# Cross attention of a decoder layer: mask tiles of the next query block turned straight into place, and the output projection split into single tiles

## The chip, the cores and the metric

The kernel runs on one core of one Trainium2 chip. The metric is the device time of one execution in microseconds. PE is TensorE, PEld its weight loads, DVE is VectorE, ACT is ScalarE, POOL is GpSimd and SP the engine that issues most DMAs.

## The reference, cut to what matters

One decoder layer with 2048 tokens of width 256: causal self attention with one head, cross attention with 16 heads of width 16 to 1601 context rows under a dense mask, then a block with causal attention (16 heads) and 16 experts. The change is in the cross attention alone:

```python
x = x + _L0_xattn_ref(ctx_1024, ctx_1024, _layernorm(x), mask, Wq, bq, Wk, bk, Wv, bv, Wo, bo)
# in _L0_xattn_ref
logits = jnp.einsum('bhqd,bhkd->bhqk', qh, kh) / jnp.sqrt(DEPTH)
logits = logits + mask * NEG_INF_SCALE      # mask: 2048 x 1601, NEG_INF_SCALE = -1e9
attn = jax.nn.softmax(logits, axis=-1)
out = jnp.einsum('bhqk,bhkd->bhqd', attn, vh)
return out.transpose(0, 2, 1, 3).reshape(B, Sq, D_MODEL) @ Wo + bo
```

## The kernel before, in words

The cross attention is stage `B` of class `HeadsStage` (`masked` is true for it; stage `C`, the causal attention, uses the same class with `masked` false). Queries are cut into four blocks `qb` of 512, heads into four groups `g` of four, so there are 16 **blocks** `(qb, g)`, numbered 0 to 15. The "fourth blocks" are those with g = 3 that another `qb` follows: 3, 7 and 11. Keys are cut into 13 tiles (`KC`) of 128 rows, the last of 65. A block has one **slot** for each key tile, 208 slots in all; slot k of a block works on key tile k. All engines walk the same list, `program()` and `steps(slot)` (lines 489 to 537), and each takes from it the steps that are its own, in that order.

Per slot there are, in this order: scores with keys as rows for the four heads (steps `chunk`), the mask addition, exponentials (`probs`), and the product with the values (`values`, two slots behind). VectorE adds the mask for two heads (line 842, one a slot), GpSimd for the other two after ScalarE has copied their scores (lines 759 and 966). In between stand the `score` steps: for the next block, scores with queries as rows, 800 keys wide, are written by TensorE and read by VectorE, which adds the row mask and takes the minimum (line 819). 32 of them belong to a block, two or three to a slot. SP loads the row mask for them in halves (line 1037) into two buffers, each as soon as the score that used the buffer last is done.

Everything that isn't `chunk` or `values` goes through two PSUM **units** of two banks (`y_bank`), taken in turn by `y_claim`: scores, mask turns, the shifts of the next block's queries (slot 10), the turned attention output (`heads`, slot 3 of the next block, read by VectorE), its transpose (`headsT`, slot 4 after a block with g = 3) and the output projection (`project`, slot 5). A unit can be written again only when its last reader has freed it.

The additions at lines 842 and 966 need the mask with keys as rows. SP loads a mask tile into one of two stage buffers (`load_stage`, line 1043, two tiles ahead), TensorE turns it (line 643) and ScalarE evacuates it (line 747). For `qb` 0 the tiles go straight to their places (`mask_turned`, line 606) in the first slots. For later `qb` a turn stands in every third slot from slot 13 of the stage on (`turn_in`, line 477), 39 in all; ScalarE writes them to one buffer, `turned_stage`, SP copies that to DRAM (`mask2T`, line 1055), and in the fourth block SP copies each tile back to its place two slots after its last use (line 1066). ScalarE waits for the previous copy out before it overwrites the buffer (line 742).

`project` (lines 722 to 732) multiplies four tiles of 128 tokens by `Wo` (two matmuls a tile) into one unit; VectorE adds all four to the residual at once (line 870), then takes statistics (lines 875 and 878), from which GpSimd makes 1/sqrt (lines 1011 and 1014) and VectorE, two slots later, the normalized block (`norm`, lines 905 and 909; within the stage for `qb` 0 and 1 only, the other two after its end).

Fetched in passing: in block 2 SP also issues a zero fill of `slots_in` (4096 x 256 numbers, 4 MB, line 1077) and three weight loads (line 1079).

## Time and profile before

| | us |
|---|---|
| median of 3 runs | 2136.17 |
| lowest, highest | 2133.53, 2136.36 |
| the profiled execution's own time | 2134.14 |
| its span, first to last instruction | 2132.5 |
| cross attention, first mask addition of VectorE to the last one's start | 350.3 to 1152.0 |

The views give start times in microseconds from the span's start. A row of the view in order of time has the start, the time from the first to the last of the merged instructions, engine, line, operation, output<-inputs, shapes and count, and in brackets the engine's idle time just before and what ended it. The table of stretches has the stretch and its length, then for each engine the busy time and the number of instructions, then the granted TensorE clock (1.00 is 2.4 GHz, 0.50 is 1.2 GHz), the DMA share and GB/s.

### The profile page before, as it was taken

How to read it: one execution, taken by the hardware profiler on the slowest of the kernel's cores; microseconds unless marked ns; L12 is line 12 of the kernel's file. 1: busy time of each engine (PE TensorE's matmuls, PEld its weight loads, DVE VectorE, ACT ScalarE, POOL GpSimd, SP SyncE). 2: the span in 40 equal slices, each digit the busy share in tenths (PEclk: the TensorE clock that was granted, in tenths of full speed). 3: DMA queues.
4: the chain of work that ended last, by engine and by line, in shares of the span. 5: the costliest groups of instructions: out<-in, count | busy, mean ns of one | idle time of the engine just before them, and what ended most of it. 6: DMA issues, size and time to landing. Idle time of an engine off the chain costs nothing. (4 is left out here: it accounts for less than half of the span.)

```text
span 2132.5 us, 28456 instructions
## 1 busy us (share of the span) xinstructions
PE 1746.4 (82%) x9640; PEld 830.5 (39%) x9640; DVE 1395.2 (65%) x2893; ACT 1157.3 (54%) x1596; POOL 789.8 (37%) x529
## 2 busy tenths in 40 slices
PE   6889877888878888888887779999999983499990
PEld 4556622322322232222222344333333323388880
DVE  5233278898889989999987657888888814011112
ACT  2211124887878888887886425656656660122220
POOL 3056142666656666666760521110010012300006
PEclk9999967999999999999999779999999995699995
DMA  5966134455434453333210232110100020156534
GB/s 157 107 232 225 71 120 115 113 167 174 150 103 125 131 159 108 86 107 99 79 38 8 96 101 59 36 35 19 36 18 10 1 86 26 55 187 207 196 124 118
DMA packets 149078, 217.63 MB, mean 102 GB/s; under 512 B 16495, under 2 KB 110071, under 8 KB 148946
## 3 DMA queue, kind: packets, MB, share of 16 engines
q1 hardware_dynamic: 144594, 204.88, 33.1%
q0 software_dynamic: 4352, 11.09, 1.7%
q8 instruction: 70, 1.15, 0.2%
q14 instruction: 62, 0.51, 0.1%
HBM read 167.56 MB, written 49.53 MB: 102 GB/s over the span
## 5 line engine op out<-in xcount | busy, mean ns | idle before, releaser
L819 DVE CUSTOM_DVE_ANT_0 pS<-pS,k_mem 128x800 f32<-128x800 f32 (+1 forms) x512 | 500.4, 1008 | 68.5 <-PE pS L635 64.4
L772 ACT ACTIVATE probsT_mem<-probsT_mem 128x1024 f32<-128x1024 f32 (+1 forms) x416 | 435.8, 1051 | 10.6 <-DVE probsT_mem L842 7.8
L687 PE MATMUL pV<-probsT_mem,v_aug 128*17 128x512 f32 (+4 forms) x2944 | 369.3, 574 | 2.0 <-ACT probsT_mem L772 1.8
L761 ACT ACTIVATE probsT_mem<-pS 128x1024 f32<-128x1024 f32 (+3 forms) x320 | 273.1, 896 | 150.7 <-PE pS L661 80.5
L635 PE MATMUL pS<-k_mem,qm_mem 115*128 115x512 bf16 (+2 forms) x1024 | 277.3, 354 | 89.7 <-DVE xnT L819 73.0
L966 POOL TENSOR_TENSOR probsT_mem<-probsT_mem,x_mem 128x1024 f32<-128x1024 f32 x120 | 283.7, 2364 | 149.9 <-ACT probsT_mem L759 140.2
L759 ACT ACTIVATE probsT_mem<-pM 128x512 f32<-128x512 f32 (+1 forms) x390 | 232.5, 596 | 89.2 <-PE pM L661 76.5
L966 POOL TENSOR_TENSOR probsT_mem<-probsT_mem,xnT 128x1024 f32<-128x1024 f32 (+1 forms) x75 | 177.2, 2362 | 107.4 <-ACT probsT_mem L759 103.6
L635 PEld LDWEIGHTS pS<-k_mem,qm_mem 115*128 115x128 bf16 x1024 | 67.5, 99 | 356.9 <-DVE xnT L819 220.9
L822 DVE TENSOR_REDUCE x_mem<-pT 128x1 f32<-128x512 f32 x253 | 166.5, 684 | 23.1 <-PE pT L635 22.4
L661 PE MATMUL pS<-qm_mem,k_mem 115*128 115x512 bf16 (+3 forms) x640 | 176.5, 349 | 2.6 <-ACT probsT_mem L761 1.1
L842 DVE TENSOR_TENSOR probsT_mem<-pT,x_mem 128x1024 f32<-128x1024 f32 x128 | 156.1, 1220 | 0.0
L635 PE MATMUL pT<-k_mem,qm_mem 115*128 115x512 bf16 (+3 forms) x424 | 144.1, 356 | 14.3 <-DMA qm_mem<-fq_parts 6.9
L661 PE MATMUL pM<-qm_mem,k_mem 115*128 115x512 bf16 (+1 forms) x390 | 148.9, 382 | 4.6 <-ACT probsT_mem L759 3.3
L661 PE MATMUL pT<-qm_mem,k_mem 115*128 115x512 bf16 (+1 forms) x416 | 125.3, 383 | 5.9 <-DVE probsT_mem L842 4.9
L980 POOL CAST x_mem<-x_mem 128x16 bf16<-128x16 f32 x16 | 3.5, 220 | 318.6 <-PE pT L635 132.9
L1372 PE MATMUL pS<-probsT_mem,k_mem 128*128 128x256 f32 x512 | 114.7, 383 | 1.2 <-DVE probsT_mem L1415 1.2
L1415 DVE TENSOR_SCALAR probsT_mem<-pT,vecs 128x256 f32<-128x256 f32 x32 | 15.9, 540 | 140.6 <-PE pT L1392 140.6
L1407 ACT ACTIVATE probsT_mem<-pS,qm_mem 128x256 f32<-128x256 f32 x128 | 52.9, 472 | 99.1 <-PE pS L1372 99.0
L1372 PEld LDWEIGHTS pS<-probsT_mem,k_mem 128*128 128x128 f32 x512 | 98.3, 192 | 15.1 <-issue 1.6
L928 POOL TENSOR_SCALAR k_mem<-k_mem 128x1601 f32<-128x1601 f32 x16 | 68.2, 4260 | 96.6 <-DMA k_mem<-in_mask_1x1xSxS_fk 96.5
L819 DVE CUSTOM_DVE_ANT_0 pT<-pT,causal 128x128 f32<-128x128 f32 (+3 forms) x171 | 83.9, 512 | 26.4 <-PE pT L635 26.1
(220 smaller groups left out, 2584.7 us busy)
## 6 DMA issues: line engine op xcount, KB each, us to landing
k_mem<-in_L_ffn_fc_w SPq DMA_DIRECT2D x32, 1024.0 KB, 8.0
k_mem<-mask SPq DMA_DIRECT2D x64, 400.5 KB, 3.2
k_mem<-mask SPq DMA_DIRECT2D x64, 400.0 KB, 3.3
k_mem<-in_mask_1x1xSxS_fk SPq DMA_DIRECT2D x16, 800.5 KB, 4.5
mask<-k_mem SPq DMA_DIRECT2D x16, 800.5 KB, 4.2
xnT<-mask SPq DMA_DIRECT2D x48, 256.0 KB, 3.5
mask2T<-causal SPq DMA_DIRECT2D x36, 256.0 KB
qm_mem<-cq_parts SPq DMA_DIRECT2D x112, 64.0 KB, 3.2
```

The source lines that it names most:

```text
L635: mm = pe.matmul(y_bank(st, k)[:, at:end], st.q[0:CROWS, n % 3, r, tq * P:(tq + 1) * P], st.keys[0:CROWS, GH * g + r, start + at:start + e ...
L661: mm = pe.matmul(out[0:rows, 0:QB - off], st.keys[0:CROWS, GH * g + r, kt * P:kt * P + rows], st.q[0:CROWS, n % 3, r, off:QB], start=True, ...
L687: mm = pe.matmul(pV[r * OW:r * OW + VW, off:QB], v_aug[0:rows, kt, GH * g + r, :], st.probs_of[0:rows, what % 4, r, off:QB], start=kt == 0 ...
L759: act.activation(out, scores, ACT.Copy).then_inc(st.copied, 1)
L761: act.activation(out, scores, ACT.Exp, scale=-1.0).then_inc(st.probs, 1)
L772: act.activation(out, out, ACT.Exp, scale=-1.0).then_inc(st.probs, 1)
L819: dve.tensor_tensor_reduce(scores, scores, mask, 1.0, FAR, ALU.add, ALU.min, out)\
L822: dve.tensor_reduce(out, scores, AX.X, ALU.min).then_inc(st.y_free[k % st.units], 1)
L842: ins = dve.tensor_tensor(st.probs_of[0:rows, slot % 4, pair, :], scores[0:rows, :, :], mask_turned(kt)[0:rows, :].unsqueeze(1).to_broadca ...
L928: pool.tensor_scalar(mask_rows[t % 2], mask_rows[t % 2], NEG_SCALE, None, ALU.mult)\
L966: pool.tensor_tensor(sums, sums, mask_turned(kt)[0:rows, :].unsqueeze(1).to_broadcast([rows, 2, QB]), ALU.add).then_inc(st.pool_added, 1)
L1372: mm = pe.matmul(pS[:, q, f % 2 * CAP:(f % 2 + 1) * CAP], w1_sb[:, j, b, f * P:(f + 1) * P], slot_xT[:, j, b, :], start=b == 0, stop=b == 1)
```

## The change

Turns of the next `qb`'s mask tiles stand in the fourth block, three slots after the slot that used the place last, one in each of 13 slots in a row (slots 3 to 12 and 0 to 2 of the block behind). ScalarE evacuates straight to the place, after it has waited for the two mask additions that read it. `turned_stage`, `mask2T` and SP's copies in both directions are gone; VectorE and GpSimd wait for the evacuation. In this stage `project` becomes four steps of one tile each, in slots 5, 6, 7 and 8, each with a unit of its own and its own addition; statistics follow the last. `norm` moves from slot 7 to slot 10. Stage `C` keeps two pieces of two tiles in one slot.

```diff
@@ HeadsStage
+                self.pieces_of = [(t, 1) for t in range(TQ)] if self.masked else [(0, 2), (2, 2)]
                 self.y_num = {"score": 1, "turn": 1, "shifts": GH // self.unit_banks, "heads": 1,
-                              "headsT": 2 // self.unit_banks, "project": 2 // self.unit_banks, "first_pair": 1}
+                              "headsT": 2 // self.unit_banks, "project": 1, "first_pair": 1}
...
             def turn_in(self, slot):
                 if self.masked and slot < KC - 2:
                     return slot + 2
-                if self.masked and slot >= KC and slot % 3 == 1 and (slot - KC) // 3 < KC * (NQB - 1):
-                    return KC + (slot - KC) // 3
+                n, kt = self.chunk(max(slot - 3, 0))
+                if self.masked and slot >= 3 and BLOCKS[n][1] == NG - 1 and BLOCKS[n][0] < NQB - 1:
+                    return KC * (BLOCKS[n][0] + 1) + kt
                 return None
...
-                for kind, late in (("headsT", 1), ("project", 2), ("norm", 4)):
+                steps = [("headsT", 1, None), ("norm", 7 if self.masked else 4, None)]
+                steps += [("project", 2 + p if self.masked else 2, p) for p in range(len(self.pieces_of))]
+                for kind, late, p in steps:
                     n = self.finished(slot, at + late)
                     if n is not None and n % NG == NG - 1:
-                        yield kind, n
+                        yield kind, n if p is None else (n, p)
@@ mask_here
-            j = KC * (BLOCKS[n][0] - 1) + kt
-            if j < 0:
-                wait_freed(eng, B, "turn", kt)
-            else:
-                eng.wait_ge(B.turned_in[j % 2], 16 * (j // 2 + 1))
+            wait_freed(eng, B, "turn", KC * BLOCKS[n][0] + kt)
@@ heads_pe
                 if kind == "project":
-                    wait_freed(pe, st, "headsT", what)
-                    for tq in range(TQ):
-                        at = tq % (2 * st.unit_banks) * D
-                        if at == 0:
-                            k = y_claim(pe, st, y)
+                    n, p = what
+                    wait_freed(pe, st, "headsT", n)
+                    k = y_claim(pe, st, y)
+                    first, tiles = st.pieces_of[p]
+                    for j in range(tiles):
+                        at = (first + j) * P
                         for b in range(2):
-                            mm = pe.matmul(y_bank(st, k)[:, at:at + D], st.headsT[:, b, tq * P:(tq + 1) * P],
+                            mm = pe.matmul(y_bank(st, k)[:, j * D:(j + 1) * D], st.headsT[:, b, at:at + P],
                                            w_sb[:, 3, b, :], start=b == 0, stop=b == 1)
...
+                    mm.then_inc(st.y_full, 1)
@@ heads_act
                     if what >= KC:
-                        if what > KC:
-                            act.wait_ge(st.turned_out, 16 * (what - KC))
-                        out = turned_stage
+                        last = st.first[NG * (what // KC) - 1] + kt
+                        act.wait_ge(st.dve_added, last + 1)
+                        act.wait_ge(st.pool_added, last + 1)
                     else:
                         act.wait_ge(part_last, N_CK + N_CQ)
-                        out = mask_turned(kt)
-                    act.activation(out[0:rows, :], y_bank(st, k)[0:rows, 0:QB], ACT.Copy)\
+                    act.activation(mask_turned(kt)[0:rows, :], y_bank(st, k)[0:rows, 0:QB], ACT.Copy)\
                        .then_inc(st.y_free[k % st.units], 1)
@@ heads_dve
+                    n, p = what
+                    first, tiles = st.pieces_of[p]
+                    t = TQ * done + first
+                    k = y_taken(dve, st, y)
+                    dve.tensor_tensor(resid[:, t:t + tiles, :],
+                                      y_bank(st, k)[:, 0:tiles * D].rearrange("p (t d) -> p t d", d=D),
+                                      resid[:, t:t + tiles, :], ALU.add).then_inc(st.y_free[k % st.units], 1)
+                    if p < len(st.pieces_of) - 1:
+                        continue
...
@@ cross_sync
-                    if turned is not None:
-                        rows = st.rows(turned % KC)
-                        wait_freed(sp, st, "turn", turned)
-                        sp.dma_start(mask2T[turned - KC, 0:rows, :], turned_stage[0:rows, :])\
-                          .then_inc(st.turned_out, 16)
...
-                        sp.wait_ge(st.turned_out, 16 * (j + 1))
...
-                        sp.dma_start(mask_turned(kt)[0:rows, :], mask2T[j, 0:rows, :]).then_inc(st.turned_in[j % 2], 16)
```

ScalarE's order in a fourth block, block 3, about its slots 1 to 5. Before, L759 copies scores, L772 takes exponentials, L779 copies the attention output, and L747 evacuates a turn to `causal` (where `turned_stage` lies):

```order
L747 ACTIVATE causal<-pS 128x512
L772 ACTIVATE probsT_mem<-probsT_mem 128x1024
L759 ACTIVATE probsT_mem<-pM 128x512
L772 ACTIVATE probsT_mem<-probsT_mem 128x1024
L779 ACTIVATE qm_mem<-pV 128x512
L759 ACTIVATE probsT_mem<-pM 128x512
L772 ACTIVATE probsT_mem<-probsT_mem 128x1024
L759 ACTIVATE probsT_mem<-pM 128x512
```

And the changed kernel from slot 3 of that block (its L740 is the evacuation, L752 the copy, L765 the exponential):

```order
L740 ACTIVATE x_mem<-pS 128x512
L765 ACTIVATE probsT_mem<-probsT_mem 128x1024
L752 ACTIVATE probsT_mem<-pM 128x512
L765 ACTIVATE probsT_mem<-probsT_mem 128x1024
L752 ACTIVATE probsT_mem<-pM 128x512
L740 ACTIVATE x_mem<-pS 128x512
L765 ACTIVATE probsT_mem<-probsT_mem 128x1024
```

An evacuation now stands in each slot here, between a copy and an exponential, and writes the place in `x_mem` that the additions read.

VectorE's order around the first projection, slots 5 to 8 of block 4. Before (L819 is a score with its minimum, shown as ISA, the second row of it reads the minimum out; L842 the mask addition; L870 the residual addition):

```order
L819 ISA pS,xnT<-pS,k_mem 128x801
L819 ISA xnT 128x1
L870 TENSOR_TENSOR x_sb<-pS,x_sb 128x1024
L875 BN_STATS xnT<-x_sb 128x6 x4
L878 BN_AGGR xnT<-xnT 128x2 x4
L819 ISA pS,xnT<-pS,k_mem 128x801
L819 ISA xnT 128x1
L842 TENSOR_TENSOR probsT_mem<-pT,x_mem 128x1024
```

And the changed kernel from the same place (L812 is the score, L835 the mask addition, L864 the residual addition):

```order
L864 TENSOR_TENSOR x_sb<-pS,x_sb 128x256
L812 ISA pS,xnT<-pS,k_mem 128x801
L812 ISA xnT 128x1
L835 TENSOR_TENSOR probsT_mem<-pT,x_mem 128x1024
L812 ISA pS,xnT<-pS,k_mem 128x800
L812 ISA xnT 128x1
L864 TENSOR_TENSOR x_sb<-pS,x_sb 128x256
```

One addition of 1024 columns has become four of 256, each between two scores; the statistics follow the fourth.

## Rows read from the trace of the kernel before

**Rows 1.** The page, part 1: busy time, share of the span, instructions.

```profile
PE 1746.4 (82%) x9640; PEld 830.5 (39%) x9640; DVE 1395.2 (65%) x2893; ACT 1157.3 (54%) x1596; POOL 789.8 (37%) x529
```

**Rows 2.** Table of stretches, one a block: blocks 0, 1, 2, 4, 8 and 11.

```profile
350.34:405.19 54.85, 44.12 (x272) 16.79 (x270) 46.47 (x79) 46.69 (x65) 31.60 (x17) 1.00 0.39 104
405.19:455.59 50.40, 42.48 (x264) 14.15 (x256) 46.44 (x81) 44.20 (x60) 33.38 (x18) 1.00 0.47 126
455.59:510.86 55.27, 45.33 (x264) 14.59 (x256) 46.58 (x81) 44.03 (x60) 33.40 (x18) 0.94 0.64 197
...
561.58:622.06 60.48, 49.03 (x288) 17.96 (x280) 51.90 (x98) 45.28 (x61) 34.67 (x20) 0.97 0.39 112
...
773.47:832.16 58.69, 48.05 (x284) 17.42 (x280) 51.55 (x98) 44.98 (x61) 34.67 (x20) 1.00 0.38 107
...
929.62:976.95 47.33, 40.49 (x244) 11.92 (x240) 45.86 (x81) 41.75 (x55) 33.43 (x18) 1.00 0.48 141
```

**Rows 3.** Order of time, block 4, slot 5: the projection, from its last score.

```profile
583.06 3.69 PE L729 MATMUL pS<-w_sb,h_mem 128*128 128x256 f32 x16 [0.76 <-DVE xnT L819]
583.72 0.14 DVE L819 DVE_READ_ACCUMULATOR2_ANT xnT<- 128x1 f32 x1
...
586.86 1.23 DVE L870 TENSOR_TENSOR x_sb<-pS,x_sb 128x1024 f32<-128x1024 f32 x1 [2.99 <-PE pS L729]
...
588.12 1.41 DVE L875 BATCH_NORM_STATS2 xnT<-x_sb 128x6 f32<-128x256 f32 x4
...
589.72 0.97 DVE L819 CUSTOM_DVE_ANT_0 pS<-pS,k_mem 128x801 f32<-128x801 f32 x1
```

**Rows 4.** Order of time, block 10, slot 3: the turned attention output.

```profile
894.31 0.63 PE L708 MATMUL pS<-ident,qm_mem 128*128 128x128 f32 x4 [0.92 <-DVE xnT L819]
...
894.97 0.14 DVE L819 DVE_READ_ACCUMULATOR2_ANT xnT<- 128x1 f32 x1
...
895.72 1.00 DVE L819 CUSTOM_DVE_ANT_0 pS<-pS,k_mem 128x800 f32<-128x800 f32 x1
```

**Rows 5.** By line, L870 and L857: durations in ns, min/median/max.

```profile
L870 DVE TENSOR_TENSOR x_sb<-pS,x_sb x4: 1225/1226/1226, 586.9 to 1168.0; 128x1024 f32<-128x1024 f32 x4
...
L857 DVE TENSOR_TENSOR h_mem<-pS,rsum x16: 424/424/425, 419.1 to 1159.2; 128x256 f32<-128x256 f32 x16
```

**Rows 6.** Order of time in block 2, and the stretch 490 to 495 us.

```profile
485.70 1.00 DVE L819 CUSTOM_DVE_ANT_0 pS<-pS,k_mem 128x801 f32<-128x801 f32 x1 [0.84 <-DMA k_mem<-mask]
...
488.29 0.60 ACT L747 ACTIVATE causal<-pS 128x512 f32<-128x512 f32 x1 [4.24 <-DMA mask2T<-causal]
...
489.49 1.00 DVE L819 CUSTOM_DVE_ANT_0 pS<-pS,k_mem 128x801 f32<-128x801 f32 x1 [1.66 <-PE pS L635]
...
490.00:495.00 5.00, 4.63 (x15) 1.01 (x16) 2.73 (x5) 4.24 (x6) 3.61 (x2) 0.50 0.22 71
```

**Rows 7.** Order of time of SP's queue in block 2.

```profile
466.78 0.68 SPq L1077 DMA_DIRECT2D slots_in<-causal  x1
467.52 8.86 SPq L1079 DMA_DIRECT2D w_sb<-in_L_ffn_k_w  x1
...
479.15 1.66 SPq L1037 DMA_DIRECT2D k_mem<-mask  x2
```

**Rows 8.** By line, L1037 (128 loads of mask rows): issue to landing.

```profile
DMA to landing us min/median/max: 3.0/3.2/6.7
```

**Rows 9.** Order of time behind block 4's normalization, and the stretch beside it.

```profile
606.61 1.00 DVE L819 CUSTOM_DVE_ANT_0 pS<-pS,k_mem 128x801 f32<-128x801 f32 x1 [1.38 <-PE pS L635]
...
602.60:606.00 3.40, 3.40 (x13) 0.58 (x11) 2.18 (x3) 1.54 (x2) 0.88 (x1) 0.50 0.43 141
```

**Rows 10.** Order of time at the stage's end: the last projection.

```profile
1162.74 5.19 PE L729 MATMUL pS<-w_sb,h_mem 128*128 128x256 f32 x16 [1.11 <-ACT h_mem L792]
...
1167.97 1.23 DVE L870 TENSOR_TENSOR x_sb<-pS,x_sb 128x1024 f32<-128x1024 f32 x1 [8.36 <-PE pS L729]
```

**Rows 11.** By line, L1043 (52 stage loads): issue to landing.

```profile
DMA to landing us min/median/max: 2.3/3.4/6.7
```

More of the change, by code:

```diff
@@ L186, in decoder_program @@
         mask2 = nc.dram_tensor("mask2", [S, SC], F32).ap()
-        mask2T = nc.dram_tensor("mask2T", [KC * (NQB - 1), P, QB], F32).ap()
         block = ctx.enter_context(nc.Block())
@@ L399, in __init__ @@
                 self.y_full = sem(name + "_y_full")
-                self.y_free = [sem(f"{name}_y_free{n}") for n in range(3 if causal_keys else 2)]
+                self.y_free = [sem(f"{name}_y_free{n}") for n in range(3)]
                 self.min_ready = sem(name + "_min_ready")
@@ L411, in __init__ @@
                     self.copied = sem(name + "_copied")
-                    self.turned_out = sem(name + "_turned_out")
-                    self.turned_in = [sem(f"{name}_turned_in{n}") for n in range(2)]
                     self.dve_added = sem(name + "_dve_added")
@@ L536, in program @@
                 yield self.chunks, "headsT", last
-                yield self.chunks, "project", last
+                for p in range(len(self.pieces_of)):
+                    yield self.chunks, "project", (last, p)
             def last_item(self, item):
@@ L593, in wait_item @@
                 eng.wait_ge(st.y_free[k % st.units], k // st.units + 1)
-        turned_stage = causal[:, BANK:3 * BANK].bitcast(F32)
         def mask_here(eng, n, kt):
-            j = KC * (BLOCKS[n][0] - 1) + kt
-            if j < 0:
-                wait_freed(eng, B, "turn", kt)
-            else:
-                eng.wait_ge(B.turned_in[j % 2], 16 * (j // 2 + 1))
+            wait_freed(eng, B, "turn", KC * BLOCKS[n][0] + kt)
         def mask_turned(kt):
@@ L790, in heads_act @@
                         if b == 0 and what >= NG:
-                            act.wait_ge(st.y_full, st.y_at["project", what - NG] + st.y_num["project"])
+                            act.wait_ge(st.y_full, st.y_at["project", (what - NG, len(st.pieces_of) - 1)] + 1)
                         act.activation(st.headsT[:, b:b + st.unit_banks, :].rearrange("p b q -> p (b q)"),
@@ L866, in heads_dve @@
                         dve.wait_ge(bias_added, 1 if st.masked else 2)
-                    tiles = 2 * st.unit_banks
-                    for t in range(TQ * done, TQ * (done + 1), tiles):
-                        k = y_taken(dve, st, y)
-                        dve.tensor_tensor(resid[:, t:t + tiles, :],
-                                          y_bank(st, k).rearrange("p (t d) -> p t d", d=D),
-                                          resid[:, t:t + tiles, :], ALU.add).then_inc(st.y_free[k % st.units], 1)
-                    wait_freed(dve, st, "project", what)
+                    n, p = what
[7 more added lines that the diff above has]
+                        continue
+                    for m in range(len(st.pieces_of)):
+                        wait_freed(dve, st, "project", (n, m))
                     for t in range(TQ * done, TQ * done + TQ):
@@ L998, in heads_pool @@
                         cleared += 1
-                if kind == "project":
+                if kind == "project" and what[1] == len(st.pieces_of) - 1:
                     t = TQ * done
@@ L1005, in heads_pool @@
                     if st.causal_keys:
-                        wait_freed(pool, st, "project", what)
+                        for m in range(len(st.pieces_of)):
+                            wait_freed(pool, st, "project", (what[0], m))
                         pool.tensor_tensor(x_sb[:, t:t + TQ, :], x_sb[:, t:t + TQ, :], h_sb[:, t:t + TQ, :], ALU.add)\
@@ L1048, in cross_sync @@
             st = B
-            turned = None
             for slot, kind, what in st.program():
-                if kind == "chunk" and what == 1:
-                    if turned is not None:
-                        rows = st.rows(turned % KC)
-                        wait_freed(sp, st, "turn", turned)
-                        sp.dma_start(mask2T[turned - KC, 0:rows, :], turned_stage[0:rows, :])\
-                          .then_inc(st.turned_out, 16)
-                        turned = None
-                    n, kt = st.chunk(max(slot - 2, 0))
-                    if slot >= 2 and BLOCKS[n][1] == NG - 1 and BLOCKS[n][0] < NQB - 1:
-                        j, rows = KC * BLOCKS[n][0] + kt, st.rows(kt)
-                        sp.wait_ge(st.dve_added, slot - 1)
-                        sp.wait_ge(st.pool_added, slot - 1)
-                        sp.wait_ge(st.turned_out, 16 * (j + 1))
-                        if j >= 2:
-                            sp.wait_ge(st.turned_in[j % 2], 16 * (j // 2))
-                        sp.dma_start(mask_turned(kt)[0:rows, :], mask2T[j, 0:rows, :]).then_inc(st.turned_in[j % 2], 16)
-                if kind == "turn" and what >= KC:
-                    turned = what
                 if kind == "score":
```

4 lines of the change are left out of this document (1 added, 3 removed).

## Prediction

> **What bounds the kernel now.** I read the busy shares first: TensorE 82%, VectorE 65%, ScalarE 54% of the span [rows 1]. Those are averages over stages, and the change touches one stage, the cross attention. So next comes the table of stretches with one row for each of its blocks; a block is thirteen slots, and its edges are the starts of every thirteenth mask addition on VectorE (208 slots in 16 blocks; block 0 begins at 350.34). The reader is to see that VectorE sets the pace there: in block 11, which has no mask turn in it, it is busy 45.86 of 47.33 us, while TensorE and ScalarE have about 6 us to spare [rows 2]. Hence a term of this prediction is time in which VectorE stands idle or works longer; what TensorE, ScalarE, GpSimd or the queue gain beside it is worth nothing. Last I read the order in time around the three places at which a block is longer than block 11: turns, the projection, and one stall.
>
> **A turn, and why moving it is about neutral.** TensorE writes scores into two PSUM units in turn, and VectorE reads the one while the other is filled. A turn takes a unit between two scores, so VectorE waits once until the next score is written. Block 0 has eleven turns, ten of them in consecutive slots, and is 54.85 - 47.33 = 7.5 us longer than block 11: 0.68 us for each. Block 1 has four, every third slot, and is 3.07 us longer: 0.77 each [rows 2]. Dense turns thus cost no more than scattered ones. The change keeps all 39 later turns and puts them in slots 3 to 12 of a fourth block and 0 to 2 of the next, so each of the thirteen places in a block gets a turn three times. Scattered over every third slot each place got three as well, since 3 and 13 share no factor. The sum of the visible waits is therefore the same but for two: in block 4 (slot 6) and block 8 (slot 8) a turn fell under the VectorE-only work behind the projection and the normalization and cost nothing. Moved, they cost 2 x 0.7 = **+1.4 us**. Blocks 1, 2, 5, 6 and 9 shorten by some 3 us each, blocks 3, 7 and 11 lengthen by about 7; nobody should read a gain off one block.
>
> **What the removed copies are worth.** The two DMAs of each turn (39 out, 39 back) leave SP's queue, and ScalarE no longer waits for the previous write before it evacuates. Almost everywhere that wait was already over. In block 2 it was not: ScalarE idles 4.24 us for a write, the units stay taken, VectorE idles 1.66 us before one score and more just behind it, and the granted clock is then 0.50 (the lower of its two levels, 1.2 GHz) from 490 to 495 us [rows 6]. Block 2 is 7.9 us longer than block 11; its four turns explain 4 x 0.75 = 3.0, so the stall cost 4.9. The cause stands in the queue's rows: at 466.78 SP issues a 4 MB zero fill and behind it weights, the first of which holds SP for 8.86 us, so that the next mask rows go out only at 479.15 [rows 7]. One score already waited 0.84 us for such rows [rows 6]. That wait stays. VectorE will reach it about 0.7 us sooner (one turn less on the way), and two transfers less stand in the queue; I leave 0.9 us of the stall: **-4.0 us** (between 0, if VectorE waits for the rows as long as the stall cost, and -4.9).
>
> Here a rule of the Trainium skill bears (DMA: Bandwidth & Descriptors, "Queues, rings and completion order"): on each DMA engine the descriptors of one issuing queue are consumed in ring order. By it the mask rows cannot overtake the zero fill, whatever this change removes; at its worst the term would be 0 and the sum -2.7 instead of -6.7. The trace agrees as far as it goes: those loads land in 3.2 us in the median and in 6.7 at most [rows 8].
>
> **The projection in four pieces.** Before, eight matmuls take TensorE 3.69 us in block 4, VectorE idles 2.99, adds for 1.23 and then does statistics for 1.6; from the last score's end to the next score, 583.87 to 589.72, are 5.85 us [rows 3]. Blocks 4, 8 and 12 have this. Now there are four pieces of two matmuls (0.92 us) in slots 5 to 8, each added by VectorE. An addition of 128x256 has no row before; the same shape read from PSUM takes 0.424 us, so four cost 1.70 against 1.23 [rows 5]. A piece takes a unit between two scores like the attention-output transposes, whose gap between scores is 894.97 to 895.72 = 0.75 us with 0.63 us on TensorE, VectorE's own work lying inside it [rows 4]. Pieces in slots with two scores should get 0.75; in slots with three (5 and 7) the piece's unit comes free only when the last score starts, and the extra 0.3 us of TensorE shows: 1.05. The last piece is followed by the statistics, which hide its refill: 0.42 + 1.7 = 2.1. Sum 1.05 + 0.75 + 1.05 + 2.15 = 5.0 against 5.85: -0.85 for each of three, **-2.6 us**. Bounds: -4.5 if each of the three costs 0.75, 0 if each costs 1.25. GpSimd's wait for the statistics (behind its mask additions) becomes shorter, and it has idle time in every block [rows 2].
>
> **At the end of the stage** nothing covers the projection: TensorE works 5.19 us, then VectorE adds for 1.23 [rows 10]. Now the first three additions run beside later matmuls, and only the last remains: 0.42 - 1.23 = **-0.8 us**, the surest term.
>
> **The normalization, three slots later**, is 2.8 us of VectorE work as before. In block 4 TensorE had little to do beside it, a turn followed, the clock stood at 0.50 from 602.6 to 606, and VectorE idled 1.38 us for a score [rows 9]; in block 8 no such thing happened (clock 1.00 in [rows 2]). After the change no turn follows it, but the shifts of the next block stand just ahead. I take half of the 1.4 us: **-0.7 us** (from -1.4 to +1.4).
>
> The last stage (causal attention) keeps its two pieces in one slot; only names change: 0.
>
> **Sum:** +1.4 - 4.0 - 2.6 - 0.8 - 0.7 = -6.7 us against the profiled execution's own 2134.14 (span 2132.5), which is 2.03 under the median of the three runs, 2136.17, and within their range. Set against that median: **2129.5 us**, 0.31% faster.
>
> **Rivals.**
> - *The stall moves to VectorE.* By ring order the mask rows come late behind the zero fill, and VectorE, 0.7 us earlier there, stands as long as ScalarE did. For it: the 0.84 us wait. Against it: a block reads eight halves of mask rows, 47.33 / 8 = 5.9 us each, and each is asked for three halves ahead, 17.7 us, so that only the first behind the fill is short of time. The term of 4.0 is lost: 2133.5. Chance 0.14.
> - *Every piece waits.* If the pieces find TensorE late each time, the split gains nothing in blocks 4, 8 and 12: 2132.1. For it: TensorE has a values step just ahead. Chance 0.12.
> - *Slower: the stage tile is late in the dense blocks.* A turn needs a tile whose load is issued only when the turn two slots earlier has been read, and SP stands in line there, waiting for scores before it loads mask rows. TensorE would stand at the turn with the next scores behind it. It decides when issue to landing exceeds two slots, 2 x 54.85 / 13 = 8.4 us. If each of the 33 tiles that aren't loaded ahead came 0.4 us late, +13 us: 2142.7. Against it: landings of 3.4 us in the median, 6.7 at most [rows 11], and block 0, which does exactly this at clock 1.00. Chance 0.07.
> - *The clock falls again* behind the moved normalization in blocks 4 and 8 and once in a dense block: three times 1.4 us, so 2134.4. Chance 0.07.
>
> **How the numbers follow.** The forecast has 0.60: its own range, with all terms at their ends, goes from 2124.5 to 2132. A change of 0.2% (4.3 us) is about what a measurement of this kernel tells from none; the line is at 2131.9. Faster holds the forecast and half of the cases in which one term fails partly: 0.71. Same holds the first, second and fourth rival: 0.22. Slower holds the third: 0.07. For 8 in 10 the range takes in the first rival: 2124 to 2135.
>
> **What would show it.** Right: block 2 (no turn) near 48 us with no ScalarE wait for a write, a VectorE wait for mask rows of about 1 us at most, clock 1.00 there; fourth blocks of 54 to 56 us; gaps of 0.7 to 1.1 us around three of the four pieces, with additions of 0.42 us. Wrong: fourth blocks above 57 us, a ScalarE or TensorE wait for a stage load, VectorE waits for mask rows of several us in block 2, or new stretches at clock 0.50.

## The result, and the profile after

The changed kernel takes 2126.3 us (median of 6 runs, 2125.26 to 2127.34), the kernel before 2134.51 us beside it (6 runs, 2128.61 to 2136.36): a ratio of 0.9964, 95% interval 0.9951 to 0.9976. That is faster by 0.36%. The profiled execution took 2127.34 us, span 2125.7, against 2134.14 and 2132.5 before.

The page's busy shares first:

```profile
PE 1746.8 (82%) x9640; PEld 829.0 (39%) x9640; DVE 1399.7 (66%) x2905; ACT 1156.5 (54%) x1596; POOL 790.6 (37%) x529
```

They answer to [rows 1]: VectorE has 12 instructions more (four additions for one, in four places) and 4.5 us more of work. Of these the residual additions are 1.9 us (16 x 0.423 against 4 x 1.226). Another 2.8 us lie behind the cross attention, in 16 additions of 128x512 that the change doesn't touch. The other engines move by 1.5 us or less. No share tells where 6.8 us went. The table of stretches does, cut as in [rows 2] at every thirteenth mask addition; here are blocks 0 to 4, then 8 and 12:

```profile
350.37:404.39 54.02, 43.68 (x269) 16.35 (x266) 46.37 (x79) 46.31 (x64) 31.64 (x17) 1.00 0.38 104
404.39:451.73 47.34, 40.56 (x246) 11.91 (x240) 45.87 (x83) 41.98 (x56) 33.47 (x18) 1.00 0.30 80
451.73:499.06 47.33, 40.56 (x246) 11.92 (x240) 45.86 (x81) 41.98 (x56) 33.47 (x18) 1.00 0.59 186
499.06:554.29 55.23, 45.59 (x291) 17.41 (x284) 46.88 (x81) 47.54 (x67) 33.41 (x18) 1.00 0.44 118
554.29:612.18 57.89, 48.84 (x280) 16.74 (x272) 52.29 (x101) 43.50 (x59) 34.66 (x20) 0.97 0.27 76
...
762.10:820.16 58.06, 48.74 (x280) 16.74 (x272) 52.28 (x101) 43.57 (x59) 34.65 (x20) 0.97 0.27 75
970.06:1025.01 54.95, 47.00 (x280) 16.72 (x272) 49.80 (x95) 43.87 (x59) 34.65 (x20) 1.00 0.24 70
```

Blocks 1 and 2 now are like block 11 of before, 47.33 us: block 1 lost its four turns, block 2 its turns and the whole stall, and its clock is 1.00 where it was 0.94. The stretch of block 3 holds eleven turns and is 55.23 us, 7.9 over block 2; block 0, with ten, is 54.02. (The turn of a block's slot 0 stands ahead of the addition that marks the edge, so it falls into the stretch before.) Blocks 7 and 11 are the same to 0.01. From the first mask addition to the last one's end the stage is 796.78 us, was 802.87: -6.1.

The queue's rows in block 2, in order of time, which answer to [rows 7]:

```profile
460.62 0.68 SPq L1056 DMA_DIRECT2D slots_in<-causal  x1
461.35 9.40 SPq L1058 DMA_DIRECT2D w_sb<-in_L_ffn_k_w  x1
...
473.50 25.15 SPq L1035 DMA_DIRECT2D k_mem<-mask  x7
```

By line, the seven mask rows' loads of 470 to 500 us, from issue to landing, and in order of time the first score that needs one of them:

```profile
DMA to landing us min/median/max: 3.0/4.0/6.2
...
479.26 1.03 DVE L812 CUSTOM_DVE_ANT_0 pS<-pS,k_mem 128x801 f32<-128x801 f32 x1
```

The fill and the weights hold the queue as before, and the first mask rows behind them still land late: 5.5 to 6.2 us for the first three (the five from 475 to 500 us in the kernel before: median 6.4). But the first is issued 473.50 - 451.73 = 21.8 us into the block, where it was 479.15 - 455.59 = 23.6 us. That is won ahead of the fill, which itself goes out 8.9 us into the block and not 11.2: SP has no turned tile to copy there and no turn to wait for any more. From the fill to the mask rows it takes 12.9 us, before 12.4. No VectorE wait for mask rows is left in the block, neither the 0.84 us of [rows 6] nor the 0.9 that the forecast kept. It is a narrow escape: those rows land at 473.50 + 5.5 = 479.0, and the score that needs them, the twentieth of the block, begins at 479.26.

The first pieces of the projection, in order of time, block 4 (the whole of it was [rows 3]):

```profile
576.24 1.03 DVE L812 CUSTOM_DVE_ANT_0 pS<-pS,k_mem 128x801 f32<-128x801 f32 x1
...
576.53 1.10 PE L724 MATMUL pS<-w_sb,h_mem 128*128 128x256 f32 x4 [0.76 <-DVE xnT L812]
...
577.73 0.42 DVE L864 TENSOR_TENSOR x_sb<-pS,x_sb 128x256 f32<-128x256 f32 x1 [0.40 <-PE pS L724]
...
578.23 1.00 DVE L812 CUSTOM_DVE_ANT_0 pS<-pS,k_mem 128x801 f32<-128x801 f32 x1
...
580.56 1.00 DVE L812 CUSTOM_DVE_ANT_0 pS<-pS,k_mem 128x800 f32<-128x800 f32 x1 [0.20 <-PE pS L629]
...
581.48 0.42 DVE L864 TENSOR_TENSOR x_sb<-pS,x_sb 128x256 f32<-128x256 f32 x1
...
582.23 1.00 DVE L812 CUSTOM_DVE_ANT_0 pS<-pS,k_mem 128x800 f32<-128x800 f32 x1 [0.33 <-PE pS L629]
```

A piece is two matmuls, which the trace counts as four; its row lasts 1.10 us. The reader is to see two sorts of gap. In slot 5 VectorE waits 0.40 for the piece, adds 0.42 and goes on: 577.33 to 578.23, 0.9 between the two scores. In slot 6 the piece is in time, but the scores on either side of it are not: 0.20, then 0.42 of addition, then 0.33, together 0.95. From mask addition to mask addition, slots 5 to 8 are longer than those of block 5, which holds neither turns nor pieces, by 1.0, 1.0, 1.1 and 2.2 us, 5.3 together; before, slot 5 alone was longer by 5.9.

The normalization in slot 10 of block 4, in order of time:

```profile
600.22 1.00 DVE L812 CUSTOM_DVE_ANT_0 pS<-pS,k_mem 128x800 f32<-128x800 f32 x1 [1.29 <-PE pS L629]
...
601.13 1.38 DVE L902 TENSOR_SCALAR h_mem<-x_sb,xnT,rstd 128x256 f32<-128x256 f32 x4
...
610.32 1.00 DVE L812 CUSTOM_DVE_ANT_0 pS<-pS,k_mem 128x801 f32<-128x801 f32 x1 [0.51 <-PE pS L629]
```

The stretches at the lower clock behind it and behind that of block 8:

```profile
606.10:609.50 3.40, 3.33 (x13) 0.47 (x11) 3.40 (x6) 2.10 (x3) 0.52 (x1) 0.50 0.29 109
814.30:817.70 3.40, 3.05 (x12) 0.47 (x11) 3.32 (x7) 2.00 (x3) 0.91 (x1) 0.51 0.25 95
```

Before, only block 4 had such a fall [rows 9], now blocks 4 and 8 both have one, at some 0.7 us each in slot 12 (VectorE waits 0.51 for a score).

The end of the stage, which answers to [rows 10]:

```profile
1155.55 5.45 PE L724 MATMUL pS<-w_sb,h_mem 128*128 128x256 f32 x16 [1.11 <-ACT h_mem L785]
...
1161.04 0.42 DVE L864 TENSOR_TENSOR x_sb<-pS,x_sb 128x256 f32<-128x256 f32 x1 [0.44 <-PE pS L724]
1161.60 1.40 DVE L872 BATCH_NORM_STATS2 xnT<-x_sb 128x6 f32<-128x256 f32 x4
```

From the first matmul to the statistics it is 6.05 us, was 6.46.

### The profile page after: what moved, and what is told of

Same layout as the page of the kernel before. It is cut to its first block and busy times, and to the rows that moved or that the text cites. A ratio compares the mean times of both kernels' runs of the same rounds, so it can differ in the third digit from the quotient of the medians.

```text
span 2125.7 us, 28340 instructions
## 1 busy us (share of the span) xinstructions
PE 1746.8 (82%) x9640; PEld 829.0 (39%) x9640; DVE 1399.7 (66%) x2905; ACT 1156.5 (54%) x1596; POOL 790.6 (37%) x529
## 5 line engine op out<-in xcount | busy, mean ns | idle before, releaser
L812 DVE CUSTOM_DVE_ANT_0 pS<-pS,k_mem 128x800 f32<-128x800 f32 (+1 forms) x512 | 500.4, 1006 | 67.2 <-PE pS L629 64.2
L765 ACT ACTIVATE probsT_mem<-probsT_mem 128x1024 f32<-128x1024 f32 (+1 forms) x416 | 435.8, 1051 | 11.2 <-DVE probsT_mem L835 9.2
L752 ACT ACTIVATE probsT_mem<-pM 128x512 f32<-128x512 f32 (+1 forms) x390 | 232.4, 596 | 87.7 <-PE pM L655 75.6
L835 DVE TENSOR_TENSOR probsT_mem<-pT,x_mem 128x1024 f32<-128x1024 f32 x128 | 155.9, 1218 | 0.0
L812 DVE CUSTOM_DVE_ANT_0 pT<-pT,causal 128x128 f32<-128x128 f32 (+3 forms) x171 | 83.7, 510 | 26.6 <-PE pT L629 26.2
```

Of the source, the lines that this page charges most:

```text
L752: act.activation(out, scores, ACT.Copy).then_inc(st.copied, 1)
L765: act.activation(out, out, ACT.Exp, scale=-1.0).then_inc(st.probs, 1)
L812: dve.tensor_tensor_reduce(scores, scores, mask, 1.0, FAR, ALU.add, ALU.min, out)\
L835: ins = dve.tensor_tensor(st.probs_of[0:rows, slot % 4, pair, :], scores[0:rows, :, :], mask_turned(kt)[0:rows, :].unsqueeze(1).to_broadca ...
```

## The experiments

Runs of one group had the same chip and shared their runs of the kernel before; each time stands with its own ratio to that kernel. All use the changed kernel but where another is named.

**The turns alone** (the projection in one piece again, the normalization back in slot 7):

```diff
-self.pieces_of = [(t, 1) for t in range(TQ)] if self.masked else [(0, 2), (2, 2)]
+self.pieces_of = [(0, 4)] if self.masked else [(0, 2), (2, 2)]
...
-steps = [("headsT", 1, None), ("norm", 7 if self.masked else 4, None)]
+steps = [("headsT", 1, None), ("norm", 4, None)]
```

> The turns straight into place alone: the projection is one piece of four tiles in slot 5 and the normalization in slot 7, as before. Theory (block table of both traces): the stall of block 2 goes (-4.9), two turns lose their cover (+1.4), block 4's clock fall behind a turn goes (about -1), while the projection stays at 5.9 us in blocks 4, 8 and 12 and in full at the stage's end. So 4.5 us under before, some 2.3 over the changed kernel: about 2129 to 2130. Block 2 must be 47.3 long and the fourth blocks 55.2. Rival: the split of the projection carries the gain; then this one is within 2 us of before (2134.5) and block 2 keeps a wait.

2133.4 us (11 runs, 2132.71 to 2136.09), ratio 1.0001 (0.9992 to 1.001): a miss by 4 us. Block 2 is 47.33 and the fourth blocks 55.23, as expected; the stall is gone. The gain is lost elsewhere, and the table of stretches shows where: block 0, block 12, and a stretch in each.

```profile
347.77:403.36 55.59, 45.34 (x269) 16.64 (x267) 46.46 (x79) 46.40 (x64) 31.59 (x17) 0.97 0.36 100
354.50:357.90 3.40, 3.23 (x13) 0.73 (x13) 2.26 (x5) 2.58 (x4) 0.47 (x2) 0.51 0.67 198
...
971.32:1027.67 56.35, 48.30 (x280) 16.94 (x272) 49.26 (x92) 43.61 (x59) 34.67 (x20) 0.97 0.24 68
1003.10:1006.50 3.40, 3.22 (x12) 0.57 (x13) 3.11 (x7) 1.79 (x3) 2.31 (x2) 0.50 0.17 66
```

The granted clock falls to its lower level in block 0 (1.6 us longer than in the changed kernel) and in block 12, two slots behind the one-piece projection (0.8 us there). Blocks 4 and 8 have one fall each, as in the changed kernel, but at other places (593.5 and 794.9). The fall in block 0 is not the turns' doing: the code up to there is the same in both kernels, this execution entered the stage 2.6 us sooner, at 347.77, and the kernels below with the old turns show the same fall. Block 12's fall is not of the projection alone either, since the kernel before has the same slot without it.

**The pieces alone** (the turns as before, through DRAM; all removed lines of the turn are put back, of which two stand here):

```diff
+mask2T = nc.dram_tensor("mask2T", [KC * (NQB - 1), P, QB], F32).ap()
...
+if self.masked and slot >= KC and slot % 3 == 1 and (slot - KC) // 3 < KC * (NQB - 1):
+    return KC + (slot - KC) // 3
```

> The projection in four pieces and the normalization in slot 10 alone: mask turns in every third slot with the copy to DRAM and back, as before. Theory: 0.5 to 0.6 us saved in each of blocks 4, 8 and 12, 0.8 at the stage's end, and a fall of the clock more or less (0.7 to 1.4 each): 2.4 under before, about 2132. Block 2 must keep its stall: about 55 long, with ScalarE waiting some 4 us for the write to mask2T. Rival: the pieces are what gained; then about 2127 to 2128.

2130.12 us (11 runs), ratio 0.9982 (0.9972 to 0.9992). The stall of block 2 is there, in the table of stretches and in order of time:

```profile
454.91:508.26 53.35, 42.81 (x262) 13.87 (x256) 46.52 (x81) 43.78 (x60) 33.41 (x18) 1.00 0.65 204
...
485.07 1.00 DVE L821 CUSTOM_DVE_ANT_0 pS<-pS,k_mem 128x801 f32<-128x801 f32 x1 [0.90 <-DMA k_mem<-mask]
487.61 0.60 ACT L749 ACTIVATE causal<-pS 128x512 f32<-128x512 f32 x1 [4.25 <-DMA mask2T<-causal]
```

So it belongs to the turn's way through DRAM and to nothing in the projection. But block 2 is 53.35 us, not the expected 55: with the same wait of ScalarE the clock here stays at 1.00, where it fell for 6.8 us from 489.9 in the kernel before. Of that kernel's stall some 1.9 us (55.27 - 53.35) thus came with the fall, and this execution's gain holds them though the pieces have no part in block 2. Block 0 has the fall of 1.6 us here as well. Block 12 fell from 54.04 to 53.47 us, -0.6 for a projection in pieces, where the forecast had -0.85 and the changed kernel's slots give -0.6.

**The fill later, in the kernel before** (the zero fill and its weights out of block 2, into block 12, which has no turns there):

```diff
-if kind == "values" and what == 2 * KC:
+if kind == "values" and what == 12 * KC:
```

> The kernel before with one line moved: the zero fill of slots_in and the three weight loads behind it are issued in block 12, where no turn is left, not in block 2. Nothing else is changed. Theory: ScalarE's wait for the write to mask2T in block 2 comes from the queue behind the fill and from nothing else; block 2 falls from 55.3 to 50.3 (four turns, as block 1), the granted clock there stays at 1.00, and the kernel is 4.9 us under before: 2129.6, though the copies to DRAM and back are all still there. Block 12 stays at 54.0, as mask rows have enough lead. Rival: the copies as such delay ScalarE or hold the queue in many slots; then the time is that of before.

2128.81 us (12 runs), ratio 0.9982 (0.9973 to 0.999). Block 2 keeps its turns and its copies and loses the stall:

```profile
454.80:505.09 50.29, 42.63 (x262) 13.90 (x256) 46.23 (x81) 43.91 (x60) 33.43 (x18) 1.00 0.41 117
971.10:1025.13 54.03, 45.67 (x270) 15.69 (x264) 48.88 (x92) 42.78 (x57) 34.71 (x20) 1.00 0.54 169
```

50.29 against 55.27, so the stall with the fall of the clock behind it is worth 5.0 us, and block 12 takes the fill for nothing (54.04 before). Away from the fill no cost of the copies through DRAM shows: block 2 is now as long as block 1.

**The fill in a dense block** (the other way round: the changed kernel, its fill in block 3):

```diff
-if kind == "values" and what == 2 * KC:
+if kind == "values" and what == 3 * KC + 2:
```

> The changed kernel with the zero fill and the three weight loads issued in block 3 (slot 4), among the dense turns, not in block 2. Theory: SP is held 12.9 us from the fill to the next mask rows, and a turn needs a stage tile whose load is issued two slots ahead (8.4 us): TensorE stands at a turn for 12.9 + 3 to 7 - 8.4, some 8 to 11 us, the clock falls to 0.50 behind it, and the kernel is 8 to 14 us slower than the changed one: 2134 to 2140. So the gain hangs on the fill lying in a block without turns. Rival: loads and turns have enough slack; then 2126.

2139.47 us (10 runs), ratio 1.0023 (1.0013 to 1.0033): slower than both kernels. Block 3 is 65.33 us. Order of time of the queue, of TensorE and of VectorE:

```profile
515.25 8.26 SPq L1058 DMA_DIRECT2D w_sb<-in_L_ffn_k_w  x1
...
527.73 1.19 SPq L1041 DMA_DIRECT2D xnT<-mask  x2
...
534.33 1.12 PE L637 MATMUL pS<-ident,xnT 128*128 128x128 f32 x4 [9.57 <-DMA xnT<-mask]
...
536.15 1.00 DVE L812 CUSTOM_DVE_ANT_0 pS<-pS,k_mem 128x800 f32<-128x800 f32 x1 [10.40 <-PE pS L629]
```

This is the prediction's third rival made to happen: TensorE stands at a turn for a stage load, the scores stand behind it, and VectorE idles 10.4 us. Two things make the load late: SP issues it only at 527.73, behind 14 us of fill and weights, and it then takes 6.6 us to land, where the median of all 52 is 3.3. Here the Trainium skill bears again (DMA: Bandwidth & Descriptors, "Queues, rings and completion order"): what one queue issued is consumed in ring order on each DMA engine. The trace fits: the fill lands at 529.6 us, then the three weights, then the loads behind them from 533.4 to 536.1, all in the order in which they were issued. So the change moves no risk out of the kernel. It moves the turns out of block 2, where the fill happens to stand.

**No later turns** (block 0's turned mask is used for all blocks, so the additions of blocks 4 to 15 take the wrong rows; 39 turns and their loads are left out):

```diff
-if self.masked and slot >= 3 and BLOCKS[n][1] == NG - 1 and BLOCKS[n][0] < NQB - 1:
+if self.masked and slot >= 3 and False:
```

> The changed kernel without the 39 later turns and their loads: the additions of later query blocks read the mask tiles of the first 512 queries. It prices the turns. Theory: a turn is a wait of VectorE of 0.7 us for the next score, in a dense row as well: 39 x 0.72 = 28 us, 2098; blocks 3, 7 and 11 fall from 55.2 to 47.3. Rival: the turns' work is partly hidden by ScalarE or TensorE time that is short anyway; then the gain is under 15 us.

2103.12 us (4 runs), ratio 0.9859 (0.9845 to 0.9874). Blocks 3, 7 and 11 are 47.34 us; the stage is 26.3 us shorter than the changed kernel's in the profiled executions, though block 0 has the fall of the clock again (55.59). That is 0.67 us for each of 39 turns, and 0.71 without that fall, as [rows 2] had said. The time of 2098 was missed by 5 us: besides that fall, the code behind the stage, which is the same, took 4.5 us more than in the changed kernel, while this execution had entered the stage 2.5 us sooner. The 26.3 us are also about the most that a better place for the 39 turns could give.

**The turn behind the mask addition's scores** (one line moved: the turn is issued behind the step that feeds VectorE's mask addition, not ahead of it):

```diff
-if self.turn_in(slot) is not None:
-    yield "turn", self.turn_in(slot)
 if self.masked and slot:
...
 yield "chunk", 1
+if self.turn_in(slot) is not None:
+    yield "turn", self.turn_in(slot)
 yield from (("score", item) for item in self.quarter(slot, 2))
```

> The changed kernel with one step moved: in each slot the turn stands behind the mask addition's scores (chunk 1), not ahead of the first score step. VectorE then has its addition of 1.22 us between the score ahead of the turn and the score behind it. Theory: the 0.7 us of a turn is the refill of the unit between two scores that VectorE reads back to back, so the addition covers it; 50 turns (39 and the 11 in block 0) give back up to 35 us: 2091 to 2100, blocks 3, 7 and 11 near 48. Rival: the turn costs what TensorE and ScalarE spend on it, or delays the addition's own scores; then the blocks stay at 55 or get longer: 2126 or more.

2112.78 us (4 runs), ratio 0.9901 (0.9884 to 0.9917): right in direction, about half in size. Order of time in block 3:

```profile
517.52 0.63 PE L637 MATMUL pS<-ident,xnT 128*128 128x128 f32 x4 [0.25 <-DVE xnT L812]
...
518.18 1.22 DVE L835 TENSOR_TENSOR probsT_mem<-pT,x_mem 128x1024 f32<-128x1024 f32 x1
...
519.28 0.51 PE L629 MATMUL pS<-k_mem,qm_mem 115*128 115x512 bf16 x2
...
519.94 1.00 DVE L812 CUSTOM_DVE_ANT_0 pS<-pS,k_mem 128x800 f32<-128x800 f32 x1 [0.54 <-PE pS L629]
```

While the turn holds the unit, VectorE now has 1.22 us of mask addition to do, which needs no unit. What is left of the wait, 0.2 to 0.54 us, is TensorE's own order: in this slot the turn, a chunk of scores and the values step (1.05 us) stand ahead of the next score. Blocks 3, 7 and 11 fall from 55.23 to 51.91.

**All steps that take a unit behind it** (the same for heads, their transposes, the pieces and the normalization, which the program yields in one place):

```diff
 if self.turn_in(slot) is not None:
     yield "turn", self.turn_in(slot)
+if self.masked:
+    yield from self.finish(slot)
...
+if not self.masked:
+    yield from self.finish(slot)
```

> As the kernel with the turn behind the addition, and the other steps that take a unit of their own stand there too: the turned attention output, its transpose, the four projection pieces and the normalization. Theory: each projection piece then costs only its addition of 0.42 us (before it 1.0 to 1.2), the transpose nothing (0.9), the turned output 0.68 (0.78): 3 x (3 x 0.6 + 0.9) + 16 x 0.1, some 9 to 10 us under the kernel with only the turn moved. Rival: TensorE's two steps in one slot come too late for the next score; then it is the same within 3 us.

2111.25 us (4 runs, 2106.94 to 2111.84), ratio 0.9888 (0.9872 to 0.9905). The rival's "the same within 3 us" held, though not its reason: 1.5 us under the last, which the intervals don't tell from none. Slots 5 to 8 of block 4 are longer than block 5's by 0.4, 1.1, 0.4 and 2.1 us, 4.0 together instead of 5.3, so the pieces did gain from the better place. But the clock stands at the lower level for longer, 13.6 us in blocks 4, 8 and 12 where it was 6.8 us in blocks 4 and 8, and slots 10 give most of the gain back (0.3, 1.1 and 1.8 us longer in blocks 4, 8 and 12). The blocks' stretches:

```profile
544.85:601.65 56.80, 49.13 (x281) 17.15 (x280) 52.14 (x101) 44.61 (x60) 34.69 (x20) 0.97 0.28 78
747.85:805.84 57.99, 50.26 (x281) 17.73 (x280) 52.20 (x101) 44.76 (x60) 34.70 (x20) 0.94 0.30 77
952.04:1007.46 55.42, 48.93 (x281) 17.11 (x280) 49.26 (x95) 44.51 (x60) 34.63 (x20) 0.97 0.25 71
```

It has the lowest time of the kernels here that do all the work, 0.8% under the changed one by the two ratios; the kernel with only the turn moved is not clearly behind it.

**The shifts too** (the last kernel, each block's two shift units split over two slots):

```diff
+for h in range(self.halves):
+    if self.shifts_in(slot - h) is not None:
+        yield "shifts", (self.shifts_in(slot - h), h)
 yield from self.finish(slot)
...
-if self.shifts_in(slot) is not None:
-    yield "shifts", self.shifts_in(slot)
```

> As the kernel with all steps behind the addition, and the two units of shifts of a next block are taken in slots 10 and 11, each behind the addition, not both in slot 10 ahead of a score. Theory: the 1.3 us that VectorE idles in slot 10 of each of 15 blocks goes: up to 19 us more. Rival: the shifts wait for GpSimd's split of the minimum, which is done only in slot 10, so that TensorE stands there ahead of the next score, as it does now: then the same within 5 us.

2128.94 us (10 runs), ratio 0.9978 (0.9968 to 0.9987), some 18 us worse than the last, where up to 19 us of gain had been expected. The shifts need GpSimd's split of the minima; moved earlier, TensorE comes to them before that is done and stands, with everything behind it. In order of time, block 4:

```profile
593.02 1.01 PE L708 MATMUL pS<-ident_bf,xnT 128*3 128x128 bf16 x8 [4.33 <-POOL xnT L999]
```

The stretch of block 5:

```profile
607.05:655.99 48.94, 42.22 (x247) 12.16 (x240) 45.86 (x81) 41.89 (x56) 33.42 (x18) 0.97 0.29 77
```

Block 5, with no turn or piece in it, was 47.20 us at clock 1.00.

**Why the turns alone gained nothing** (the turns, one-piece projection, the normalization in slot 10; the edit is against the kernel with the turns alone):

```diff
-steps = [("headsT", 1, None), ("norm", 4, None)]
+steps = [("headsT", 1, None), ("norm", 7 if self.masked else 4, None)]
```

> The change's turns and its normalization in slot 10, but the projection of blocks 4, 8 and 12 in one piece of two double banks as before; all of the computation is done. It asks why the turns alone (2133.4 us) came out 7 us over the changed kernel. Theory: it is the one-piece projection, with the falls of the granted clock behind it; block 12 of the kernel with the turns alone has no normalization and yet shows the fall (3.4 us at 0.50 from 1003.1). Then moving the normalization helps little: slots 5 of blocks 4, 8 and 12 stay at 9.8 us, the falls behind them stay, block 12 is 56.3 us, and the time is 2131 to 2134. Rival: the projection and the normalization lying close together, in slots 5 and 7, make the falls; then blocks 4 and 8 lose theirs and the time is 2128 to 2130.

2132.55 us (12 runs), ratio 0.9986 (0.9974 to 0.9999). The time is the theory's; its reason holds for block 12 alone. Slots 5 stay at 9.8 us, and block 12 keeps the fall behind its one-piece projection. In blocks 4 and 8 the falls moved with the normalization, to 607.2 and 815.4, where the changed kernel has them (606.1 and 814.3). So in these two blocks a fall comes with either form of the projection.

```profile
553.39:611.89 58.50, 48.57 (x280) 16.88 (x272) 51.72 (x100) 43.55 (x59) 34.67 (x20) 0.97 0.27 75
970.69:1026.87 56.18, 48.16 (x280) 17.13 (x272) 49.28 (x92) 43.61 (x59) 34.68 (x20) 0.97 0.25 69
1003.20:1006.60 3.40, 3.40 (x13) 0.72 (x13) 2.87 (x6) 1.55 (x3) 2.79 (x2) 0.50 0.02 6
```

**The normalization in slot 9**, away from the shifts, in the changed kernel and in the fastest one:

```diff
-("norm", 7 if self.masked else 4, None)
+("norm", 6 if self.masked else 4, None)
```

> The changed kernel with the normalization of blocks 4 and 8 in slot 9, not slot 10, so that it no longer stands in the slot of the shifts; all of the computation is done. Theory: in slot 10 the normalization (1.6 us of VectorE) comes on top of the 1.3 us in which VectorE waits in that slot anyway, TensorE stands idle for both in a row, and the clock falls behind it (606.1 and 814.3, 3.4 us each), at about 0.7 us a time. Apart, slot 9 grows from 3.4 to about 6.0, slot 10 is 5.4, the two falls go, block 4 is 57.2 and block 8 57.3: 2125.0 us, 1.3 under the changed kernel. Rival: a normalization anywhere leaves TensorE idle for its 1.6 us, and the falls stay: 2126.3 us, blocks 4 and 8 at 57.9 and 58.1.

> The kernel with every step that takes a unit behind the mask addition (2111.25 us), with the normalization in slot 9 of blocks 4 and 8; all of the computation is done. There slot 10 of block 4 took 8.2 us and of block 8 9.0 us, against 5.4 where nothing is added, so 2.8 and 3.6 us for a normalization of 1.6. Theory: the normalization and the shifts in one slot are what lengthen it; apart they cost 2.0 to 2.6 us in each of the two blocks, and the time is 2109 to 2110.5. Rival: the falls of the clock only move to another slot, and the time stays at 2111 to 2112.

2134.17 us (12 runs), ratio 0.9997 (0.9985 to 1.0009), and 2115.89 us (5 runs), ratio 0.9908 (0.9893 to 0.9923): 8 and 4.6 us above the same kernels with slot 10, where a gain of 1 or 2 had been expected (the intervals of the second pair touch). The falls stayed, as the rivals had it, but the time went up, as neither theory nor rival had it. By line, the normalization's eight VectorE instructions, of the first, then of the second kernel:

```profile
L902 DVE TENSOR_SCALAR h_mem<-x_sb,xnT,rstd x8: 395/412/1043, 595.7 to 806.7; 128x256 f32<-128x256 f32 x8
```

```profile
L908 DVE TENSOR_SCALAR h_mem<-x_sb,xnT,rstd x8: 401/860/2440, 586.7 to 796.9; 128x256 f32<-128x256 f32 x8
```

In the changed kernel the same eight take 404 to 411 ns. The second kernel's order of time shows what stood beside the long ones:

```profile
585.50 2.35 POOL L969 TENSOR_TENSOR probsT_mem<-probsT_mem,xnT 128x1024 f32<-128x1024 f32 x1 [0.17 <-POOL rstd L1018]
588.10 2.43 POOL L969 TENSOR_TENSOR probsT_mem<-probsT_mem,xnT 128x1024 f32<-128x1024 f32 x1 [0.26 <-POOL probsT_mem L969]
...
586.68 4.33 DVE L908 TENSOR_SCALAR h_mem<-x_sb,xnT,rstd 128x256 f32<-128x256 f32 x4
```

The four begin while GpSimd adds a mask (585.50 to 587.85), the first takes 1.32 us, and the third of them, 588.24 to 590.68, lasts until its next addition is over (590.53). In slot 10 of the changed kernel GpSimd happens to pause (600.6 to 602.9). In the first kernel this costs 0.64 us in each of two blocks; its blocks 4 and 8 are 59.50 and 60.35 us, with falls of the clock of 3.4 and 6.8 us behind, together 3.9 us more in its profiled execution (2130.74). The other 3.4 us of its median stand in no profile here; that is open.

## Why the prediction was right, and where it wasn't

Forecast 2129.5 us (0.31% faster), measured 2126.3 (0.36% faster by the ratio); the sum -6.7 us, the profiled executions -6.8. Not every term behind the sum held. The sizes below are differences of slots or rows between the two profiled executions.

- **Turns, +1.4: +1.6, held.** Slot by slot against block 5 of the changed kernel, the 39 turns cost about 28.1 us now and 26.5 before (block 2 taken from the run with the fill later), and the two that had cost nothing are among the difference. Dense turns cost 0.72 us each, as forecast. Only blocks 3 and 7 grew by 4.5 and 4.8 us, not by 7: they had held four turns before.
- **The stall, -4.0: -5.0.** It went whole. The failing step is "that wait stays", and the reason given for it: VectorE came to the score in question not 0.7 but 2.4 us sooner in the block (27.53 us, against 29.97 with the old turns and the fill moved out), as three turns fewer lay on the way, and the rows landed 2.8 us sooner (27.3 against 30.1). That left 0.2 us to spare, which is luck. Nor was the 0.84 us of [rows 6] all the DMA's: that score stood behind a turn and began only 0.1 us earlier in its block without the fill. That the fill is the cause of the stall is shown twice: moved out, the old kernel loses the stall; moved into a dense block, the new one gets a worse one. The first rival (the wait moves to VectorE) did not happen.
- **The projection, -2.6: about -1.7.** The mechanism was right, its size off: 5.3 us against 5.9, not 5.0 against 5.85. The step that failed is "pieces in slots with two scores should get 0.75": in slot 6 the piece cost 1.0, since VectorE's 0.42 us of addition is too short to cover TensorE's refill and it idles before the next score as well. The turned attention output, from which 0.75 was taken, has 0.68 us of VectorE work inside the gap. The other three pieces came within 0.1 us.
- **The end of the stage, -0.8 ("the surest term"): -0.4** between the first matmul and the statistics. The last addition is 0.8 us shorter, but the sixteen matmuls took 5.45 us instead of 5.19. Another 1.1 us was won between the last mask addition and the projection, in a piece where the clock was lower for 6.8 us instead of 10.2; no step of the change explains it.
- **The normalization, -0.7: -0.7, by luck.** Block 4 got better by 1.3, block 8, where the forecast saw no fall, got worse by 0.6. Half of one block's fall had been taken for the sum of both. The fourth rival named the place.
- **What no term held.** In blocks 10 and 13 two small waits went, -0.3 us together; behind the stage the same code took about 0.8 us more. Neither is explained.

So the sum came out in part by luck: the stall gave 1.0 us more than forecast, the turns, the projection and the stage's end 1.5 less, and what no term held (-1.1, -0.3, +0.8) made up for it. And the terms don't add as the forecast took them to: turns alone gave 0.0 us and pieces alone -3.8 against the kernel before, both together -7.7 (by the ratios). In the profiled executions the turns alone have a stage 5.3 us longer than both together (802.10 against 796.78): 1.6 is three projections, 2.4 the falls of the clock in blocks 0 and 12, which the changed kernel doesn't have, and the last 1.3 lies in the normalization of block 4 and in small waits of blocks 9, 10 and 13. So the parts and the whole differ largely by falls of the clock, and the one in block 0 is in code that neither part changed. In block 12 the fall came in both kernels with the new turns and one piece, and of those with the new turns and four pieces only in the three that have all steps behind the addition. That the split keeps the clock up there is suggested by this, not shown. What decides whether a given projection is followed by a fall is open: block 12 of the kernel before has the same 9.8 us slot, and no fall.

## What to carry to other kernels

When a step takes a buffer from the pacing engine, it matters what that engine has to do meanwhile, and not only how often the step comes: the same turns moved behind a piece of VectorE work that needs no unit were worth 13 us by the ratios, more than the whole change. Keep bulk transfers out of stretches whose loads are just in time; look for them in the queue's rows before blaming the waiting instruction. And measure parts together as well as alone where the granted clock moves.

## What the runs showed of the hardware that was not expected

- A VectorE instruction that reads and writes only SBUF waited for GpSimd: 2.44 us instead of 0.41 beside a GpSimd addition of 2.43. The Trainium skill states it (SBUF — State Buffer, "Who interferes with whom"): the two engines share a pair of ports, whoever starts first keeps it for its whole instruction, and tensor_scalar is among the VectorE operations that can want it. The trace agrees: the VectorE instruction ended 0.15 us after GpSimd's. The mask addition that VectorE began at 585.54 in the same trace, with one input in PSUM, took its usual 1.22 us beside the same GpSimd addition.
- Falls of the granted clock to 0.50, of 3.4 us or twice that, came at other places in nearly every kernel, also in code that was the same: kernels entered the cross attention at either 347.2 to 348.1 or 349.4 to 350.4 us, and five of the six that entered early had a fall some 7 us later that took 1.6 back.
